# Splitting W2 once per expert ahead of the blocks, and keeping W1's parts in W1's own column order

**Profile.** One profiled execution on the slowest core, in us unless ns is written; L12 is line 12 of the kernel. 1 busy time (PEld: TensorE's weight loads), 2 busy tenths in 40 slices (PEclk: granted clock), 3 DMA queues, 4 the chain that ended last, 5 costly groups with the idle time before them and its releaser, 6 DMA issues. The chain is left out here.

```text
span 1085.0 us, 19281 instructions
## 1 busy us (share of the span) xinstructions
PE 943.5 (87%) x4864; PEld 618.3 (57%) x4864; DVE 851.7 (78%) x2149; ACT 696.3 (64%) x1232; POOL 460.0 (42%) x457
## 2 busy tenths in 40 slices
PE   3788589999617999999998899999996789999995
PEld 2567377777403445555554455555543567777774
DVE  6877469999528878888887888898963589999868
ACT  0457378888510676666665566766673478888784
POOL 4777238888721102011413204130304518888830
PEclk9999789999855999999999899999997789999998
DMA  7113644445214213130414014131100445454335
GB/s 181 48 48 129 229 127 155 155 155 156 75 61 137 78 35 114 36 112 21 133 36 125 28 35 132 33 100 36 56 3 21 144 121 156 155 155 155 101 102 157
DMA packets 88997, 109.54 MB, mean 101 GB/s; under 512 B 14616, under 2 KB 52632, under 8 KB 88920
## 3 DMA queue, kind: packets, MB, share of 16 engines
q1 hardware_dynamic: 78936, 88.09, 26.9%
q0 software_dynamic: 9984, 20.60, 5.7%
HBM read 62.41 MB, written 41.45 MB: 96 GB/s over the span
## 5 line engine op out<-in xcount | busy, mean ns | idle before, releaser
L1099 DVE TENSOR_REDUCE sb_nmax<-banks 128x1 f32<-128x512 f32 x512 | 331.4, 681 | 40.8 <-PE banks L938 33.4
L1037 ACT ACTIVATE sb_probs<-banks 128x512 f32<-128x512 f32 x320 | 179.3, 605 | 123.6 <-PE banks L947 119.0
L947 PE MATMUL banks<-sb_xb,sb_xT 128*128 128x512 f32 x512 | 228.5, 451 | 2.7 <-ACT sb_probs L1037 2.3
L938 PE MATMUL banks<-sb_xT,sb_xb 128*128 128x512 f32 x512 | 212.6, 423 | 18.3 <-DVE sb_nmax L1099 10.7
L796 POOL DMA_INDIRECT expert_rows<-sb_y_rows,sb_result_i x184 | 196.1, 1066 | 50.5 <-issue 49.6
L707 DVE TENSOR_TENSOR sb_h_lo<-banks,sb_h_hi 128x512 fp32r<-128x512 f32 x248 | 165.8, 687 | 44.6 <-ACT sb_h_hi L410 43.2
L947 PEld LDWEIGHTS banks<-sb_xb,sb_xT 128*128 128x128 f32 x512 | 96.0, 189 | 128.6 <-ACT sb_probs L1037 76.2
L410 ACT ACTIVATE sb_h_hi<-banks 128x512 fp32r<-128x512 f32 x248 | 148.8, 600 | 13.3 <-PE banks L297 1.3
L404 ACT ACTIVATE banks<-banks,sb_b_col 128x512 f32<-128x512 f32 x184 | 122.7, 667 | 26.4 <-PE banks L297 14.0
L938 PEld LDWEIGHTS banks<-sb_xT,sb_xb 128*128 128x128 f32 x512 | 99.4, 195 | 56.5 <-DVE sb_nmax L1099 36.5
L773 POOL DMA_INDIRECT sorted_rows<-sb_y_rows,sb_row_i x64 | 62.5, 976 | 93.8 <-DVE sb_row_i L542 76.5
(11 more groups left out here) (177 smaller groups left out, 1723.5 us busy)
## 6 DMA issues: line engine op xcount, KB each, us to landing
sb_w_raw<-in_L_ffn_W_dram SPq DMA_DIRECT2D x92, 256.0 KB
sb_x_rows<-sorted_rows SPq DMA_DIRECT2D x46, 260.0 KB
sb_picked<-expert_rows SPq DMA_DIRECT2D x16, 512.0 KB, 4.6
sb_xb<-q_stacks SPq DMA_DIRECT2D x32, 192.0 KB
sb_xT<-k_stacks SPq DMA_DIRECT2D x128, 48.0 KB
sorted_rows<-sb_no_tokens SPq DMA_DIRECT2D x16, 260.0 KB, 2.7
sb_xT<-sb_probs SPq DMA_DIRECT2D x4, 1024.0 KB, 9.9
q_stacks<-sb_qk_hi SPq DMA_DIRECT2D x14, 256.0 KB
```

Source lines behind the costliest of these rows:

```text
L938: pe.matmul(bank[:, S_BANK + third(par, j), :], q_st[:, g, qt * P:(qt + 1) * P], k_st[:, g, r, :], start=True, stop=True).then_inc(at["s_p ...
L947: pe.matmul(bank[:, ST_BANK + third(par, s), :], k_st[:, g, r, kt * P:(kt + 1) * P], q_st[:, g, :], start=True, stop=True).then_inc(at["st ...
L1037: act.activation(ring(s), bank[:, ST_BANK + third(par, s), :], ACT.Exp).then_inc(at["probs"], 1)
L1099: dve.tensor_reduce(nmax[:, g % 2, r:r + 1, qt], bank[:, S_BANK + third(par, j):S_BANK + third(par, j) + 1, :], AX.X, ALU.max, negate=True ...
```

**Timings so far.**

| what | value |
|---|---|
| median of 3 runs | 1088.5 us (1086.73 to 1088.76) |
| the profiled execution, and its span | 1086.71 us, 1085.0 us |
| busy: PE, DVE, ACT, POOL | 943.5, 851.7, 696.3, 460.0 us |
| 900 to 1000 us (expert blocks): PE, DVE, ACT, POOL busy | 99.01, 94.09, 87.39, 83.76 us |
| 900 to 1000 us: granted clock, DMA share, rate | 1.00, 0.50, 154 GB/s |
| 75 to 100 us (head): PE, DVE, ACT, POOL busy | 22.53, 18.64, 15.60, 19.20 us |
| 75 to 100 us: granted clock, DMA share, rate | 0.93, 0.21, 71 GB/s |
| POOL indirect store of result rows, L796, x184 | mean 1066 ns, 50.5 us idle before in all |

**Computes.**

```python
# x: 8 x 512 tokens of width 128; 8 experts, top 2; W1 (8,128,512), W2 (8,512,128)
def ffn(x):
    logits = x @ Wg
    top_vals, top_idx = top_k(logits, 2)
    combine = zeros((T, 8)).at[arange(T)[:, None], top_idx].add(softmax(top_vals))
    h = relu(einsum('td,edf->tef', x, W1) + b1)
    sparse = einsum('te,tef,efd->td', combine, h, W2) + combine @ b2
    return sparse + relu(x @ Ws1 + bs1) @ Ws2 + bs2

x = x + 0.5 * ffn(layernorm(x))
x = x + attention(layernorm(x))      # 16 heads of 8, sequences of 512
x = x + 0.5 * ffn(layernorm(x))      # the same weights again
```

**Modification.** W2 of each expert is loaded once in the head of the program, beside the steps k = 0 to 3 of the shared expert, two experts a step. ScalarE makes the high part, VectorE the low part, and both are stored side by side in DRAM (512 KB per expert). Each expert block of both layers then loads the two parts, with a load of their own, and the splitting of W2 in the blocks on VectorE and GpSimd is gone. The parts of W1 are kept in the order in which W1 lies in DRAM, so the cast and the subtraction are contiguous, and TensorE reads the columns of a chunk with a stride of four elements. Some semaphores are merged.

```diff
+    w2_kept = nc.dram_tensor("w2_parts", (E, P, 2 * F), F32, kind="Internal").ap()
...
-        w1_hi = sb("w1_hi", [P, 2, FC, P], F32R); w1_lo = sb("w1_lo", [P, 2, FC, P], F32R)
-        w2_hi = sb("w2_hi", [P, 2, FC, P], F32R); w2_lo = sb("w2_lo", [P, 2, FC, P], F32R)
+        w1_hi = sb("w1_hi", [P, 2, P, FC], F32R); w1_lo = sb("w1_lo", [P, 2, P, FC], F32R)
+        w2_parts = sb("w2_parts", [P, 2, 2, FC, P], F32R)
+        w2_whole = (w1_raw[:, 0], w2_raw[:, 0])
...
+        def w2_split_at(k):
+            return (2 * k, 2 * k + 1) if 0 <= 2 * k < E else ()
...
# TensorE, expert blocks
-                pe.wait_ge(s["loaded"][par], 48 * (half + 1))
+                pe.wait_ge(s["loaded"][par], 32 * (half + 1))
-                    wh, wl, xh, xl = w1_hi[:, par, c, :], w1_lo[:, par, c, :], xb_hi[:, par, :], xb_lo[:, par, :]
+                    wh, wl, xh, xl = w1_hi[:, par, :, c], w1_lo[:, par, :, c], xb_hi[:, par, :], xb_lo[:, par, :]
-                    wh, wl = w2_hi[:, par, c, :], w2_lo[:, par, c, :]
+                    wh, wl = w2_parts[:, par, 0, c, :], w2_parts[:, par, 1, c, :]
                     if c == 0:
-                        pe.wait_ge(s["w2_lo"], k + 1)
+                        pe.wait_ge(s["w2_in"][par], 16 * (half + 1))
...
# ScalarE, head
+                if place == 2:
+                    for e in w2_split_at(k):
+                        act.wait_ge(w2_whole_in, 16 * (e + 1))
+                        wait(act, w2_stored, 16 * (e - 1))
+                        act.activation(w2_parts[:, e % 2, 0, :, :].rearrange("p c d -> p (c d)"), w2_whole[e % 2], ACT.Copy)\
+                           .then_inc(w2_high, 1)
...
# VectorE, head
                     norm(b + 1)
+                    for e in w2_split_at(k):
+                        dve.wait_ge(w2_high, e + 1)
+                        dve.tensor_tensor(w2_parts[:, e % 2, 1, :, :].rearrange("p c d -> p (c d)"), w2_whole[e % 2],
+                                          w2_parts[:, e % 2, 0, :, :].rearrange("p c d -> p (c d)").bitcast(F32),
+                                          ALU.subtract).then_inc(w2_low, 1)
...
-            dve.wait_ge(x_first, 16)
+            dve.wait_ge(x_first, 32)
...
# VectorE, expert blocks
-                dve.tensor_copy(w1_hi[:, par, :, :], w1_raw[:, par, :].rearrange("d (p c) -> d c p", c=FC))\
+                dve.tensor_copy(w1_hi[:, par, :, :].rearrange("d p c -> d (p c)"), w1_raw[:, par, :])\
                    .then_inc(s["w1_hi"], 1)
...
-                dve.tensor_tensor(w1_lo[:, par, :, :], w1_raw[:, par, :].rearrange("d (p c) -> d c p", c=FC),
-                                  w1_hi[:, par, :, :].bitcast(F32), ALU.subtract).then_inc(s["w1_lo"], 1)
-            def w2(k, par, half):
-                dve.wait_ge(s["loaded"][par], 48 * (half + 1))
-                wait(dve, s["h_used"], FC * (k - 1))
-                dve.tensor_copy(w2_hi[:, par, :, :].rearrange("p c d -> p (c d)"), w2_raw[:, par, :])\
-                   .then_inc(s["w2_hi"], 1)
+                dve.tensor_tensor(w1_lo[:, par, :, :].rearrange("d p c -> d (p c)"), w1_raw[:, par, :],
+                                  w1_hi[:, par, :, :].rearrange("d p c -> d (p c)").bitcast(F32), ALU.subtract)\
+                   .then_inc(s["w1_lo"], 1)
...
# GpSimd, expert blocks
-            def w2(k, par):
-                pool.wait_ge(s["w2_hi"], k + 1)
-                pool.tensor_tensor(w2_lo[:, par, :, :].rearrange("p c d -> p (c d)"), w2_raw[:, par, :],
-                                   w2_hi[:, par, :, :].rearrange("p c d -> p (c d)").bitcast(F32), ALU.subtract)\
-                    .then_inc(s["w2_lo"], 1)
...
# SyncE, expert blocks
                 wait(sp, s["w1_lo"], k - 1)
-                wait(sp, s["w2_lo"], k - 1)
...
-                sp.dma_start(w2_raw[:, par, :], W2[bass.ds(e, 1), :, :].rearrange("o (p c) d -> (o p) (c d)", c=FC))\
-                  .then_inc(s["loaded"][par], 16)
+            def load_w2(k, par):
+                at_k = slice(k, k + 1) if isinstance(k, int) else bass.ds(k, 1)
+                e = sp.value_load(blk_e[0:1, at_k], min_val=0, max_val=E - 1)
+                wait(sp, s["h_used"], FC * (k - 1))
+                alone(sp)
+                sp.dma_start(w2_parts[:, par, :, :, :].rearrange("p h c d -> p (h c d)").bitcast(F32),
+                             w2_kept[bass.ds(e, 1), :, :].rearrange("o p f -> (o p) f")).then_inc(s["w2_in"][par], 16)
             def body(k, par, half):
-                load(k, par, half)
+                if exists(k, count):
+                    load(k, par, half)
+                if exists(k - 1, count):
+                    load_w2(k - 1, 1 - par)
...
# SyncE, head
+            for e in range(E + 1):
+                if e < E:
+                    wait(sp, w2_low, e - 1)
+                    wait(sp, w2_high, e)
+                    sp.dma_start(w2_whole[e % 2], W2[e].rearrange("(p c) d -> p (c d)", c=FC)).then_inc(w2_whole_in, 16)
+                if e > 0:
+                    sp.wait_ge(w2_low, e)
+                    wait(sp, w2_stored, 16 * (e - 1))
+                    sp.dma_start(w2_kept[e - 1], w2_parts[:, (e - 1) % 2, :, :, :].rearrange("p h c d -> p (h c d)").bitcast(F32))\
+                      .then_inc(w2_stored, 16)
             sp.wait_ge(pads_in, 32)
             sp_blocks(sp, ex[0], 0, NEX)
```

More of the change, by code:

```diff
@@ L159, in macaron @@
         xr = y_rows
-        xrT_hi, xrT_lo = (w1_hi[:, p, :, :].rearrange("p c n -> p (c n)") for p in range(2))
+        xrT_hi, xrT_lo = (w1_hi[:, p, :, :].rearrange("p n c -> p (n c)") for p in range(2))
         picked = sb("picked", [P, 2, QT, 2, D])
@@ L185, in macaron @@
         const_in = sem("const_in"); aside = sem("aside"); x_first = sem("x_first"); x_loaded = sem("x_loaded")
-        wg_in = sem("wg_in"); wg_parts = sem("wg_parts")
+        wg_parts = sem("wg_parts")
         pool_const = sem("pool_const"); dve_const = sem("dve_const"); pads_in = sem("pads_in")
@@ L201, in macaron @@
                 if kind == "expert":
-                    s |= sems(f"{kind}{f}", "result w1_hi w1_lo w2_hi w2_lo x_ps x_hi x_lo")
-                    s["loaded"] = sem2(f"loaded_{kind}{f}")
+                    s |= sems(f"{kind}{f}", "result w1_hi w1_lo x_ps x_hi x_lo")
+                    s["loaded"] = sem2(f"loaded_{kind}{f}"); s["w2_in"] = sem2(f"w2_in_{kind}{f}")
                     s["stored"] = sem2(f"stored_{kind}{f}")
                 group.append(s)
-        at = sems("att", "init biased stats mv var rstd xn nmax_parts s_ps s_read st_ps probs pv_ps ctx_raw rden "
+        at = sems("att", "biased stats mv var rstd xn nmax_parts s_ps s_read st_ps probs pv_ps ctx_raw rden "
                          "nmaxT_ps nmaxT turn_ps turned ctxT_ps ctxT o_ps added v_ps v xT_ps xT q_ps q k_ps k "
@@ L210, in macaron @@
         nmax_in = sem2("nmax_in")
-        qk_out = sem("qk_out"); stack_const = sem("stack_const"); stack_zero = sem("stack_zero")
+        w2_whole_in = sem("w2_whole_in"); w2_high = sem("w2_high"); w2_low = sem("w2_low"); w2_stored = sem("w2_stored")
+        qk_out = sem("qk_out"); stack_const = sem("stack_const")
         stack_in = sem2("stack_in")
@@ L320, in hidden, with output @@
                 product(bank[:, H_BANK + c, :], wh, wl, xh, xl, True, True).then_inc(s["h_ps"], 1)
-            def output(k, par, c):
+            def output(k, par, half, c):
                 if routed:
-                    wh, wl = w2_hi[:, par, c, :], w2_lo[:, par, c, :]
+                    wh, wl = w2_parts[:, par, 0, c, :], w2_parts[:, par, 1, c, :]
                     if c == 0:
-                        pe.wait_ge(s["w2_lo"], k + 1)
+                        pe.wait_ge(s["w2_in"][par], 16 * (half + 1))
                 else:
@@ L350, in body @@
                     if exists(k - 1 - lo, count - lo):
-                        output(k - 1, 1 - par, c)
+                        output(k - 1, 1 - par, half - 1 + par, c)
                     if c == 1 and routed and exists(k + 1, count):
@@ L667, in w1 @@
             def w1(k, par, half):
-                dve.wait_ge(s["loaded"][par], 48 * (half + 1))
+                dve.wait_ge(s["loaded"][par], 32 * (half + 1))
                 wait(dve, s["h_ps"], FC * (k - 1))
-                dve.tensor_copy(w1_hi[:, par, :, :], w1_raw[:, par, :].rearrange("d (p c) -> d c p", c=FC))\
+                dve.tensor_copy(w1_hi[:, par, :, :].rearrange("d p c -> d (p c)"), w1_raw[:, par, :])\
                    .then_inc(s["w1_hi"], 1)
@@ L728, in body @@
                 if exists(k - lo, count - lo):
-                    if routed:
-                        w2(k, par, half)
                     for c in range(FC):
@@ L799, in body @@
             def body(k, par, half):
-                if exists(k, count):
-                    w2(k, par)
                 if exists(k - 3, count):
@@ L830, in body @@
                         sp.dma_start(k_st[:, g, :, :].bitcast(F32),
```

(21 more changed lines are left out.)

**Estimate beforehand.** The prediction took TensorE, VectorE and GpSimd as nearly full in the expert blocks. 1088.5 - 14 (blocks) - 2 (tails) + 3 (head) = 1075.5 us, or 1077 for a wait that only shrinks; it predicted 1077, range 1063 to 1096.

**Outcome.** The edit cost 0.64% of the run time.

The kernel after takes 1092.83 us (median of 7 runs, 1091.87 to 1095.94) against 1087.06 us before on the same chip (7 runs, 1085.23 to 1088.76): ratio 1.0064, 95% interval 1.0053 to 1.0075. It is slower by 5.8 us; 1077 us were forecast, with a range of 1063 to 1096.

A forecast was written before the change was run, and what follows sets the result against it.

The forecast's parts named there:

- The gain of 14 us in the blocks: Expert blocks: 46 blocks, each 0.3 us shorter, were to give 14 us.
- The waits go, and a block falls from about 6.7 to 6.4 us: Expert blocks: W1's low part ready about 1 us earlier, ending TensorE's wait; block 6.76 us before, TensorE's work 6.4 us.
- The 0.41 us that the prediction read as TensorE's wait per block: Expert blocks: the weight load behind W1's low part starts 0.41 us late, once a block.
- The limit of 6.4 us: Expert blocks: TensorE's products, transposes and short refills add up to 6.4 us, estimated from their starts.
- The way to a slower result: Expert blocks: strided W1 loads outlast the products, 0.05 us on 12 loads in 46 blocks, 28 us, about 1103 us; slower 0.18.
- its 0.98 us: Expert blocks: VectorE's cast of W1, expected to fall from 0.98 us to the 0.42 us of a contiguous cast.
- The head costs 3 us: Head: eight added loads, copies, subtractions and 512 KB stores, with waits for odd experts' loads, charged at 3 us.
- the 4 us a step: Head: ScalarE and VectorE stand still some 4 us in each of four steps, waiting for the odd expert's load.
- The slack assumed to catch it: Head: VectorE's 2.15 us per step of waiting for GpSimd absorbs the standstill, GpSimd's lead partly catches the rest.
- 2 us less at the tails: Tails of the two expert phases: some 2 us less in all.
- The 512 KB load of W2 stays hidden: Expert blocks: the W2 load has one block's time and such a load lands in 4.6 us, so it should stay hidden.

**Why the prediction was wrong.**

The forecast was 1077 us and the kernel took 1092.83 us, 5.8 us over the kernel before on the same chip. The gain of 14 us in the blocks did not come at all, the cost of the head was 6.7 us and not 3, and of the 2 us at the tails 0.7 came. The main cause: the gain in the expert blocks was eaten by TensorE's own loads of W1, which the change had made strided. With nothing but these reads made contiguous, the kernel took 1077.83 us and a block 6.41 us instead of 6.73. (That kernel leaves out the right pairing of hidden columns with bias and W2 and is a measurement only; its instructions and sizes are the same.) With nothing gained in the blocks, a head longer by 6.7 us made the kernel slower than before.

- **"The waits go, and a block falls from about 6.7 to 6.4 us": the first half right, the second wrong.** VectorE's cast fell from about 1 us to 0.42, its subtraction from 1.07 to 0.68, GpSimd's 1.30 us vanished, and TensorE was idle for 0 of 80 us. The 0.41 us that the prediction read as TensorE's wait per block was idle time of the weight loads; the product behind it came only 0.15 us late there (0.38 us after the one ahead of it, from 204.19 to 204.57 us, where 0.23 is usual). The limit of 6.4 us had been formed from the starts of products with contiguous loads of 0.19 us. The column order makes each W1 load 0.31 to 0.33 us long. It does not fit behind the short products that turn a block (the second product after them comes 0.43 us behind the first, not 0.33), and it stretches the 0.229 us between products to 0.234. That is 0.3 us a block, the same 0.3 us that the waits had cost: a block took 6.71 and 6.76 us before in the two phases, 6.73 and 6.73 after. The 14 us were there, and with contiguous reads alone they came: 46 x 0.32 = 15 us.
- **The way to a slower result had been named, and underweighted.** It was that strided loads would not fit behind the products, priced at 0.05 us on each of 12 loads, with a chance of 0.18 for a slower kernel. The runs show 0.32 / 12 = 0.027 us per load, mostly in the two places after a turning. The price was too high, but the sum put it at zero, and half of it was enough to take the whole gain. The trace before held a warning, VectorE's cast with the same stride: 0.61 us or more against 0.42 us for a contiguous one. The prediction put the whole of its 0.98 us down to the stride; most of the difference was time shared with GpSimd's subtraction. The Trainium skill says in "SBUF — State Buffer", under the port swizzle, that accesses within a 16-byte line run at full rate and that each access that crosses to a new line pays. At four elements of four bytes every access is in a new line, and the loads of 0.31 against 0.19 us agree with that sentence. The same passage counts a stride of up to four fp32 elements as free; here it was not, and the measurement decides.
- **"The head costs 3 us": too low.** The mechanism was seen: the odd expert's load is issued only after the even one's copy, and ScalarE and VectorE stand still. The wait was 2.7 to 3.1 us in each of four steps for ScalarE (11.5 us in all) and 1.4 to 1.9 us for VectorE (6.4 us), less than the 4 us a step that had been forecast for both. The slack assumed to catch it, VectorE's 2.15 us and GpSimd's lead, did not suffice: GpSimd itself ran out of row numbers for 3.4 us, and the last scattered row left 6.7 us later. The forecast also had no term for TensorE's clock: behind a wait of 5.0 us for the routing it was granted 0.50 from 46 to 58 us, where it had been 1.00 before. With four buffers instead of two and both experts' loads issued one step ahead, the same work cost 0.6 us there, and the kernel took 1088.35 us, no longer different from before (ratio 1.0008, 0.9994 to 1.0023).
- **"2 us less at the tails": not there.** The last sending of result rows of the second phase began at 1042.78 us before and at 1049.20 us after, 6.4 us later, with 7.1 us of shift already at the last turning; 0.7 us were gained.
- **"The 512 KB load of W2 stays hidden": right.** It landed 3.6 us after its issue (5.1 us at most), and no wait of TensorE for it shows in the blocks.

The account in the traces: 6.7 us from the head, nothing from the blocks, 1 us back at the tails and between, gives 5.8 us. With W1's parts in their old chunk order and the loads ahead, what is left of the change, the split of W2 ahead of the blocks and the merged semaphores, took 1078.84 us against 1087.71 before (ratio 0.9933): the idea of splitting once was sound, and the two things that came with it, the strided reads and the late loads, cost more than it gave.

**What to carry to other kernels.**

Before the layout of a stationary operand is changed to help the engine that writes it, look at how TensorE reads it: in a stretch where TensorE is nearly full, a longer weight load can show in the time where short products stand ahead of it, as it did here. An idle time of zero is no sign of a gain; count the products in a fixed window before and after. When work is moved to a quieter stage, place its transfers one step ahead of the engine that needs them, since a wait for one transfer is handed on: here ScalarE's 11.5 us came with 6.4 us of waiting on VectorE and 3.4 us on GpSimd.

**What the runs showed of the hardware.**

- A load of 128 x 128 fp32r weights took 0.19 us with neighbouring columns and 0.31 to 0.33 us with a stride of 16 bytes. Behind long products most of it was hidden: 0.005 us per product came through.
- VectorE's strided cast of W1 was slow before for a reason that had not been expected. It took 612 to 641 ns (median 621) once GpSimd's subtraction was gone, with the same access pattern, and 610 to 1444 ns (median 1073) in the kernel in which GpSimd made W2's low part. The line of the kernel before:

```profile
L670 DVE CAST sb_w_hi<-sb_w_raw x46: 610/1073/1444, 122.4 to 1015.9; 128x512 fp32r<-128x512 f32 x46
```

and the same cast with W2 split in the head and W1's parts in chunk order:

```profile
L690 DVE CAST sb_w_hi<-sb_w_raw x46: 612/621/641, 134.0 to 1018.8; 128x512 fp32r<-128x512 f32 x46
```

The Trainium skill states in "SBUF — State Buffer", under who interferes with whom, that casts of VectorE can contend with GpSimd for a port pair that the two share. The two lines agree with that, and the trace before shows it pass by pass. One of its casts that began during the subtraction, and one that met none:

```profile
275.31 1.31 POOL L787 TENSOR_TENSOR sb_w_lo<-sb_w_raw,sb_w_hi 128x512 fp32r<-128x512 f32 x1
...
275.68 1.44 DVE L670 CAST sb_w_hi<-sb_w_raw 128x512 fp32r<-128x512 f32 x1
```

```profile
148.28 0.61 DVE L670 CAST sb_w_hi<-sb_w_raw 128x512 fp32r<-128x512 f32 x1
```

The first cast ran beside the subtraction for 0.94 us and took 0.50 us more. The 36 of the 46 casts that shared more than 0.3 us with it all took the shared time and 0.49 to 0.54 us more, so the cast came no further while the subtraction ran; the six that shared nothing took 0.61 to 0.63 us. No run here took GpSimd's subtraction away alone. The strided subtraction on VectorE never ran beside GpSimd's, and it took 1.07 us in both kernels.
- TensorE's clock fell in the head with the waits. It sat idle for 5.0 us up to 47.34 us; from 46 to 58 us it was granted 0.50 (1.2 GHz), and its products stood 0.42 us apart instead of 0.23. Over 36 to 90 us it was granted 0.78 and issued 203 instructions, and 0.97 before with 281. With the loads ahead it was 0.94 again, with 276.
